# Three expert blocks instead of two in each late turn, and a new order of the work around them

## The chip, the cores and the metric

The kernel runs on one core of a Trainium2 chip. The metric is the device time of one execution in microseconds (us); lower is better. The core has five engines with instruction streams of their own: TensorE (PE in the profile), VectorE (DVE), ScalarE (ACT), GpSimd (POOL) and SyncE (SP). They meet only at semaphores, which an instruction waits for or raises. Each stream runs in the order in which it was written.

## The reference

An attention layer is followed by a mixture-of-experts layer, for 8 batches of 1,024 rows of 128 numbers, so 64 tiles of 128 rows. Cut to what matters here:

```python
h = _layernorm(x) * (1 + ca) + sa
x = x + ga * _L0_attn_ref(h, ...)            # 8 heads of 64, ends in a layer norm of out @ Wout
h = _layernorm(x) * (1 + cb) + sb
# the experts: each row goes to the one of 8 experts with the highest logit
logits = h @ router_w.T
expert_ids = argmax(softmax(logits))
out_e = square(relu(h @ expert_fc[e])) @ expert_proj[e].T
x = x + gb * out_e[expert_ids]
```

## The kernel before

**Two phases.** The main sweep runs over 64 turns (`M` = 0 to 63, eight steps `s` in each), one tile of attention per turn. A tile is finished some turns later: five turns on, its projected attention output `y_o` is normalized and added to the residual (`pay`, columns D to 2D), and six turns on the second normalized row (`pay`, columns 0 to D) is transposed for the router. After a group of four tiles the router's choices are made, and POOL scatters the rows into per-expert regions in DRAM (`rows_dram`, the tile `routed_rows`; `send_rows`). Then the experts work on those regions in 72 blocks of 128 rows (`NBLK` = 72).

**A block.** SP loads 128 rows (`load`); TensorE transposes them (`turn_rows`, L1197); ScalarE copies the transpose (`copy_hT`, L658); VectorE makes its low half (`split_hT`, L977); TensorE multiplies by `fc` in 16 matmuls (`up`, L1209 and L1211); ScalarE does relu and square (L663, L668); TensorE multiplies by `proj` in 8 matmuls (`down`, L1221); VectorE's `finish` copies the row numbers (L985), multiplies by the gate (L987) and adds the residual (L990); POOL's `finish` scatters the rows to the output (L471). An `expert_turn(j)` on an engine holds that engine's parts of several blocks at once: on TensorE `turn_rows(j+3)`, `up(j+2)`, `down(j)`; on ScalarE `copy_hT(j+3)`, relu and square of block j+2; on VectorE `split_hT(j+3)`, `finish(j)`. SP issues `load(j+6)`, which waits until VectorE has finished block j-2, because the input buffer holds eight blocks.

**Late turns.** After turn 63 the sweep goes on for seven more turns (`M - 64` = 0 to 6, called late turns 0 to 6 below) to bring the last tiles through the chain. In late turns 1 to 4 a chain of links runs once per turn: VectorE writes `pay` (L1022, needs POOL's `rs_3`), TensorE transposes it (L1262), ScalarE copies it and then `y_o` (L690, L694), VectorE takes the variance of `y_o` (L741 to L749), POOL raises it to the power -1/2 (L482, `rs_1`), VectorE scales and adds (L1059, L1066), takes the next variance (L741 to L749), POOL's second power (L543, `rs_3`), and VectorE writes the next `pay`. Late turns also hold expert blocks: `tail_turns(M, s)` names the blocks of a step, and all engines use it: two blocks a turn at steps 2 and 5, blocks 1 and 2 in late turn 1 up to 11 and 12 in late turn 6. Blocks 13 to 71 follow in a plain loop.

**Order on VectorE and POOL.** VectorE runs a step's chain link first and then the step's expert turn, whose `finish(j)` waits for TensorE's `down(j)` of the same step. POOL has a hand-written order in each turn: it scatters the block of step 2 first, then does `rs_1`, then sends the routed rows (late turns 2 and 3 send two tiles each, late turn 6 four), then scatters the block of step 5, then does `rs_3`.

**Where the blocks lie.** For blocks 0 to 43 the table of rows and experts (`early_map`) is known during the main sweep. For blocks 44 to 71 it needs the counts of all rows: `late_map` computes it in small pieces, one piece behind each `expert_turn` of the plain loop. Its second piece gives the ends of the eight regions (`fill_i`, semaphore `f_m2` at 3). SP reads these eight numbers into registers (L441) and writes one block of filler rows behind each region (L444), all eight in a row ahead of `load(36)`.

Of the kernel before, what the change touches and what calls it, by code (L numbers as in the profile page):

```python
# [14 lines left out]
P = 128  # L15
# [4 lines left out]
BR = 8  # L20
UP_AHEAD = 2
T_AHEAD = 3
LD_AHEAD = 6


def build(nc, x, norm_g, wq, wkv, wout, out_g, router, fc, proj, c, wmod, out):
# [4 lines left out]
    E, _, HID = fc.shape  # L31
    TB = N // P
    NT = NB * TB
    HT = TB // 2
# [12 lines left out]
    CAP = NTOK + P  # L47
    EARLY_G = 12
    J1 = 4 * (EARLY_G + 1) - E
    NBLK = NT + E - 1 + (-(NT + E - 1)) % BR  # L50
# [7 lines left out]
    with ExitStack() as ctx:  # L58
# [79 lines left out]
        filler = sb("filler", [P, W])  # L138
# [143 lines left out]
        def known(v, lo, hi):  # L282

            return not isinstance(v, int) or lo <= v < hi
# [18 lines left out]
        def after_last(b):  # L303

            return isinstance(b, int) and b == NB
# [32 lines left out]
        def tail_turns(M, s):  # L338

            if not isinstance(M, int) or M < NT:  # L340
                return ()
            if M == NT:
                return {1: (-3, -2), 4: (-1,), 6: (0,)}.get(s, ())
            return {n: (2 * (M - NT) - 1 + k,) for k, n in enumerate((2, 5))}.get(s, ())

        TAIL_LAST = 2 * (HT + 2)

        def stages(j, *parts):

# [7 lines left out]
        def _(sp):  # L357
# [77 lines left out]

            sweep(sp, macro)

            def fill_ends():

                sp.wait_ge(f_m2, FILL_STEPS)  # L440
                ends = nc.values_load_multi_w_load_instructions(  # L441
                    fill_i[0:1, :], engines=[mybir.EngineType.SP], min_val=0, max_val=E * CAP - P)[1]
                for e in range(E):
                    sp.dma_start(rows_dram[bass.ds(ends[e], P), :], filler[:]).then_inc(f_fill, 16)  # L444

            for j in range(TAIL_LAST + 1, NBLK):
                if j + LD_AHEAD == J1 - BR:
                    fill_ends()
                if j + LD_AHEAD == J1:
                    sp.wait_ge(f_m2, M2_STEPS)  # L450
                    for k in range(PR):
                        sp.wait_ge(s_sc[k], 16 * (NT // PR + 1))
                    sp.wait_ge(f_fill, 16 * E)
                stages(j, (load, LD_AHEAD))
# [4 lines left out]
        def _(pool):  # L459
# [20 lines left out]
            def rsqrt_1(i, both):  # L480
                wait(pool, s_v1, 3 * (i + 1))
                g.tensor_tensor(rs_1[:, both], ve_1[:, both], power[:, both], ALU.pow).then_inc(s_r1, 1)  # L482
# [25 lines left out]
            def finish_at(M, s):  # L508
                for j in tail_turns(M, s):
                    stages(j, (finish, 0))  # L510

            def macro(b, par, m):
                M = b * TB + m
                ta, t, r1 = M + 9, M + 8, M - 5
                if known(M - 1, 0, NT):
                    mm = (m - 1) % TB
                    sum_o(2 * M - 1, 1)
                if known(t, 0, NT):
                    rsqrt_qk(t)
                if known(M - 1, 0, NT):  # L520
                    norm_o(2 * M - 1, 1, mm // 4, 2 * (mm % 4) + 1, 0)
                finish_at(M, 2)
                both = cols(ta, r1)
                if both:
                    rsqrt_1(M + 9, both)
                if m % 4 in (2, 3) and known(M - 10, 0, NT) and not (after_last(b) and m == 6):
                    grp = group_of(b, m)
                    k0 = (m - 10) % PR if m % 4 == 2 else (m - 9) % PR
                    q0 = M - 10 if m % 4 == 2 else M - 9
                    for n in range(2):  # L530
                        send_rows(q0 + n, k0 + n, b, grp)
                if after_last(b) and m == 6:
                    for n in range(4):
                        send_rows(M - 10 + n, (m - 10) % PR + n, b, group_of(b, m))
                finish_at(M, 4)
                finish_at(M, 5)
                if known(M, 0, NT):
                    sum_o(2 * M, 0)
                    norm_o(2 * M, 0, m // 4, 2 * (m % 4),
                           0 if m % 4 else (8 * b + 4 * (m // 4 - 1)))  # L540
                if known(r1, 0, NT):
                    wait(pool, s_v2, 3 * (M + 10))
                    g.tensor_tensor(rs_3[:], zz[:, NQK + 1:NQK + 2], power[:, 0:1], ALU.pow).then_inc(s_r3, 1)  # L543
                finish_at(M, 6)
                if isinstance(b, int) and b == 0:
                    wait(pool, s_fw[m % 2], 16 * (m // 2 + 1))
                    g.tensor_tensor(halves(fc_sb[:, m, :])[:, :, 0], fc_sb[:, m, :], top(fc_sb[:, m, :]),
                                    ALU.subtract).then_inc(s_wlo, 1)
# [179 lines left out]
        def _(dve):  # L728
# [195 lines left out]
            def late_map(u):  # L924

                if u == 0:
                    dve.wait_ge(f_tot, 2)
                    v.tensor_copy(total[:], ps_m1[:, P:P + E]).then_inc(f_m2, 1)
                if u == 1:
                    dve.wait_ge(f_m2, 1)  # L930
                    v.tensor_tensor(fill_i[:], total[:], e_base[:], ALU.add)
                    v.tensor_scalar_add(total_i[:], total[:], float(P - 1)).then_inc(f_m2, 2)
                if u == 2:
                    dve.wait_ge(f_m2, 3)
                    v.tensor_scalar(total_i[:], total_i[:], 7, None, ALU.logical_shift_right).then_inc(f_m2, 1)
                if u == 3:
                    dve.wait_ge(f_m2, 4)
                    v.tensor_copy(nblk[:], total_i[:]).then_inc(f_m2, 1)
                    v.tensor_scalar(skip[:], skip[:], float(P), float(CAP), ALU.mult, ALU.add)
                    v.tensor_scalar(base_2[:, 0:J2], blk[:, 0:J2], done[:, 0:1], None, ALU.add)  # L940
                if u == 4:
                    dve.wait_ge(f_m2, 5)
                    v.tensor_tensor(nblk[:], nblk[:], done[:, 0:E], ALU.subtract).then_inc(f_m2, 1)
                if u == 5:
                    dve.wait_ge(f_m2, 6)
                    v.tensor_tensor(tri_n, tri[:], nblk[:].rearrange("p (o e) -> p o e", o=1).broadcast_to([P, E, E]),
                                    ALU.mult)
                    v.scalar_tensor_tensor(out=jump[:], in0=nblk[:], scalar=-float(P), in1=skip[:],
                                           op0=ALU.mult, op1=ALU.add).then_inc(f_m2, 1)
                if u == 6:  # L950
                    dve.wait_ge(f_m2, 7)
                    v.tensor_reduce(upto_e[:], tri_n, AX_X, ALU.add).then_inc(f_m2, 1)
                if u == 7:
                    dve.wait_ge(f_m2, 8)
                    v.tensor_tensor(past[:, :, 0:J2], over_e(J2), over_j(upto_e[:], J2), ALU.is_ge).then_inc(f_m2, 1)
                if u == 8:
                    dve.wait_ge(f_m2, 9)
                    v.tensor_tensor(past_j[:, :, 0:J2], past[:, :, 0:J2], over_j(jump[:], J2), ALU.mult).then_inc(f_m2, 1)
                if u == 9:
                    dve.wait_ge(f_m2, 10)  # L960
                    v.tensor_reduce(exp_f[:, aft], past[:, :, 0:J2].rearrange("p e j -> p j e"), AX_X, ALU.add)
                    v.tensor_reduce(row_f[:, aft], past_j[:, :, 0:J2].rearrange("p e j -> p j e"), AX_X, ALU.add
                                    ).then_inc(f_m2, 1)
                if u == 10:
                    dve.wait_ge(f_m2, 11)
                    v.tensor_scalar(exp_tab[:, aft], exp_f[:, aft], float(E - 1), float(2 * HID), ALU.min, ALU.mult
                                    ).then_inc(f_m2, 1)
                    v.scalar_tensor_tensor(out=row_f[:, aft], in0=base_2[:, 0:J2], scalar=float(P), in1=row_f[:, aft],
                                           op0=ALU.mult, op1=ALU.add).then_inc(f_m2, 1)
                if u == 11:  # L970
                    dve.wait_ge(f_m2, 13)
                    v.tensor_scalar(row_tab[:, aft], row_f[:, aft], float(E * CAP), None, ALU.min).then_inc(f_m2, 1)
# [22 lines left out]
            def macro(b, par, m):  # L995
# [6 lines left out]
                for s in range(NS):  # L1002
# [101 lines left out]
                                            ALU.is_equal).then_inc(s_ch, 1)  # L1104
                    if final(b) and 3 <= m < 6:
                        early_map(NS * (m - 3) + s - 4)
                    for j in tail_turns(M, s):
                        expert_turn(j)

            sweep(dve, macro)  # L1110
            for j in range(TAIL_LAST + 1, NBLK):
                expert_turn(j)
                late_map(j - TAIL_LAST - 1)

        @block.tensor
        def _(pe):
# [254 lines left out]
```

## Time and profile before

| | before |
|---|---|
| median of 3 runs | 1382.97 us (1382.95 to 1383.97) |
| the profiled execution's own time | 1384.77 us |
| its span, first to last instruction | 1382.9 us |
| mean granted TensorE clock | 0.988 of full |
| busy: TensorE, VectorE, ScalarE, POOL | 94%, 84%, 66%, 58% of the span |

The profile is of one execution. A line gives the start of an instruction on the chip in us from the span's start, its duration, its engine, the kernel line, and what it writes and reads. The granted clock is 1.00 at 2.4 GHz; a stretch with a mean below that had some time at the other level, 1.2 GHz. Some buffers share memory: the blocks' input appears as `q_T`, the relu and square tiles as `probs`, `y_g` as `sq`, and `y_fin` as `qkv`.

### The profile page before, as it was taken

To read this page: it belongs to the slowest core of one execution; us is meant where nothing else is said; L and a number is where in the kernel's file an instruction comes from. 1 tells how busy PE (TensorE), PEld (TensorE's weight loads), DVE (VectorE), ACT (ScalarE), POOL (GpSimd) and SP (SyncE) were. 2 spreads that over 40 slices of the span, in tenths; PEclk is the share of its full clock that TensorE was granted. 3 is DMA by queue.
4 is the path that set the end of the run, shared out by engine and by line. 5 is a ranking of instruction groups with operands and counts; after the bars stand their busy time and mean duration, and the time that the engine had idled before them with its cause. 6 is when DMAs were issued, how large, how long until landed. Compare 5 with 4: busy or idle time off the path is not lost.

```text
span 1382.9 us, 38121 instructions
## 1 busy us (share of the span) xinstructions
PE 1295.5 (94%) x13443; PEld 981.9 (71%) x13443; DVE 1163.7 (84%) x2658; ACT 909.4 (66%) x1574; POOL 798.9 (58%) x664
## 2 busy tenths in 40 slices
PE   4489999999999999999999999999999999769997
PEld 1156677777777777777777777777777777669897
DVE  4669999999999999999999999999999898435343
ACT  2456677777777777777777777777776666436564
POOL 2444465666666666666666666666665546335344
PEclk9999999999999999999999999999999999989999
DMA  2232221112211112221111222111121002125542
GB/s 58 55 75 59 58 63 38 48 44 44 49 48 44 43 50 47 44 43 48 48 45 43 45 48 49 42 45 47 45 39 38 21 21 70 49 75 154 155 126 62
DMA packets 137929, 76.87 MB, mean 56 GB/s; under 512 B 93673, under 2 KB 131326, under 8 KB 137744
## 3 DMA queue, kind: packets, MB, share of 16 engines
q1 hardware_dynamic: 131088, 57.32, 18.8%
q0 software_dynamic: 6656, 17.12, 3.5%
q8 instruction: 112, 1.84, 0.6%
q14 instruction: 73, 0.60, 0.2%
HBM read 34.70 MB, written 19.25 MB: 39 GB/s over the span
## 4 chain that ended last, share of the span: by engine, by line
PE 59%; DVE 20%; issue 10%; POOL 4%; ACT 3%; DMA 1%; SPq 1%; DVEq 0%; POOLq 0%; ACTq 0%
PE ps_s L1147 19%; PE ps_o L1329 10%; PE ps_o L1332 10%; DVE rest L1008 7%; PE ps_s L1221 5%; PE ps_m L1157 4%; PE ps_s L1209 3%; PE ps_m L1253 2%; PE ps_s L1211 2%; POOL rq L486 2%; DVE qs L802 2%; DVE ss L779 1%; ACT sq L616 1%; DVE qn L788 1%; PE ps_m L1297 1%
## 5 line engine op out<-in xcount | busy, mean ns | idle before, releaser
L639 ACT ACTIVATE probs<-ps_s 128x1024 f32<-128x1024 f32 x512 | 524.4, 1024 | 220.8 <-PE ps_s L1147 220.3
L1008 DVE TENSOR_TENSOR rest<-probs 128x1024 bf16<-128x1024 f32 x512 | 639.4, 1251 | 3.5 <-ACT probs L639 3.1
L1147 PE MATMUL ps_s<-q_T,k_T 128*128 128x512 f16 x2048 | 527.8, 380 | 5.4 <-DMA q_T<-qs 3.9
L1329 PE MATMUL ps_o<-v_hl,probs 128*128 128x129 bf16 x4096 | 520.7, 220 | 8.9 <-DVE rest L1008 5.0
L1332 PE MATMUL ps_o<-v_hl,rest 128*128 128x129 bf16 x4096 | 520.1, 220 | 0.0
L1329 PEld LDWEIGHTS ps_o<-v_hl,probs 128*128 128x128 bf16 x4096 | 398.8, 98 | 90.5 <-DVE rest L1008 26.7
L1332 PEld LDWEIGHTS ps_o<-v_hl,rest 128*128 128x128 bf16 x4096 | 401.0, 98 | 50.4 <-issue 0.3
L491 POOL TENSOR_TENSOR o_sum<-o_raw 128x256 f32<-128x256 f32 x128 | 141.2, 1103 | 261.0 <-ACT o_raw L685 260.3
L1147 PEld LDWEIGHTS ps_s<-q_T,k_T 128*128 128x128 f16 x2048 | 192.4, 100 | 131.2 <-DMA q_T<-qs 4.4
L486 POOL TENSOR_TENSOR rq<-zz,power 128x10 f32<-128x10 f32 x64 | 178.7, 2793 | 54.7 <-DVE zz L781 54.7
L471 POOL DMA_INDIRECT routed_rows<-pay,dest_i x64 | 100.9, 1576 | 54.3 <-issue 53.3
L497 POOL TENSOR_TENSOR o_all<-o_sum,o_rin 128x256 f32<-128x256 f32 x128 | 127.5, 996 | 5.7
L471 POOL DMA_INDIRECT out_dram<-qkv,tok_i x72 | 71.3, 990 | 101.9 <-DVE qkv L990 97.5
L543 POOL TENSOR_TENSOR rs<-zz,power 128x1 f32<-128x1 f32 x64 | 78.3, 1224 | 70.9 <-DVE zz L749 69.7
L482 POOL TENSOR_TENSOR rs<-ve,power 128x2 f32<-128x2 f32 (+1 forms) x78 | 84.7, 1086 | 26.9 <-DVE ve L749 26.4
L1221 PE MATMUL ps_s<-pj_T,probs 128*128 x576 | 85.2, 294 | 0.1
L1209 PE MATMUL ps_s<-hT,fc_sb 128*128 128x128 bf16 x576 | 80.8, 230 | 3.0 <-DVE hT_lo L977 2.9
L1211 PE MATMUL ps_s<-hT_lo,fc_sb 128*128 128x128 bf16 x576 | 80.4, 225 | 0.0
L1157 PE MATMUL ps_m<-wq_sb,hT_a 128*128 128x512 f32 x128 | 77.1, 687 | 2.8 <-ACT hT_a L600 2.8
L607 ACT COPY qkv<-ps_m 128x512 f32<-128x512 f32 x64 | 37.5, 586 | 62.4 <-PE ps_m L1157 62.4
L1221 PEld LDWEIGHTS ps_s<-pj_T,probs 128*128 128x128 f32 x576 | 74.2, 202 | 3.3 <-issue 2.3
L685 ACT COPY o_raw<-ps_o 128x516 f32<-128x516 f32 x128 | 74.6, 583 | 2.7 <-PE ps_o L1332 2.7
(173 smaller groups left out, 1592.4 us busy)
## 6 DMA issues: line engine op xcount, KB each, us to landing
q_T<-routed_rows SPq DMA_DIRECT2D x72, 194.0 KB, 2.5
x_in<-in_L_attn_x_dram SPq DMA_DIRECT2D x64, 64.0 KB, 2.4
x_res<-in_L_attn_x_dram SPq DMA_DIRECT2D x64, 64.0 KB, 2.1
pay<-mod_rows SPq DMA_DIRECT2D x64, 64.0 KB, 3.2
pj_in<-n_L_ffn_expert_proj_dram SPq DMA_DIRECT2D x8, 256.0 KB, 4.0
fc_sb<-in_L_ffn_expert_fc_dram SPq DMA_DIRECT2D x8, 256.0 KB, 3.4
routed_rows<-filler SPq DMA_DIRECT2D x8, 194.0 KB, 3.1
rows_f<-mod_rows SPq DMA_DIRECT2D x8, 192.0 KB, 3.6
```

The lines of the kernel that those rows point to most:

```text
L471: return g.indirect_dma_start(dst, bass.IndirectOffsetOnAxis(ap=idx, axis=0), src, None, **bounds)
L486: g.tensor_tensor(rq[:], zz[:, 0:NQK + 1], power[:, 0:NQK + 1], ALU.pow).then_inc(s_rq, 1)
L491: g.tensor_tensor(o_sum[:], o_raw[:, um, :, 0:DH], o_raw[:, um, :, DH:2 * DH], ALU.add).then_inc(s_osum, 1)
L497: g.tensor_tensor(o_all[:, uh, :, hh * DH:(hh + 1) * DH], o_sum[:], o_rin[:, um, :].rearrange("p (t o) -> p t o", o=1).broadcast_to([P, HT ...
L639: a.activation(probs[:, k % RING, :], ps_s[:, k % 2, :, :].rearrange("p k n -> p (k n)"), ACT.Exp).then_inc(s_exp, 1)
L1008: v.tensor_tensor(rest[:, s % RING, :], pr, top(pr), ALU.subtract).then_inc(s_rest, 1)
L1147: last = te.matmul(ps_s[:, s2 % 2, jc, :], k_T[:, kp, part, ch * P:(ch + 1) * P], q_T[:, kp, half, h, :], start=(part == 0), stop=(part == 1))
L1157: te.matmul(ps_m0[:, 0:INNER], hT_a[:], wq_sb[:], start=True, stop=True).then_inc(s_jq, 1)
L1209: te.matmul(ps_s[:, 0, j % 2, c4 * P:(c4 + 1) * P], wc, top(hT[:, j % 2, :]), start=(n == 0), stop=False)
L1221: last = te.matmul(ps_s[:, 1, j % 2, 0:D], act2[:, j % 2, c4 * P:(c4 + 1) * P], wd[:, c4 * D:(c4 + 1) * D], start=(c4 == 0), stop=(c4 == H ...
L1329: te.matmul(o, top(probs[:, s1 % RING, :])[:, cols_], vv, start=(jj == 0 and jc == 0 and it % 2 == 0), stop=False, skip_group_check=True)
L1332: last = te.matmul(o, rest[:, s1 % RING, cols_], vv, start=False, stop=(jj == 3 and jc == 1), skip_group_check=True)
```

## The change

Four things differ. (1) `tail_turns` gives three blocks to each of late turns 1 to 6, at steps 2, 4 and 6, so the late turns end with block 18 and the plain loop begins with block 19. (2) VectorE gets an order of its own, `vector_turns`: its expert turns stand at steps 0, 3 and 5, each behind the chain link of that step, and the one at step 0 is that of the block that the other engines have at step 6 of the turn before. (3) POOL does `rs_1` ahead of the scatter of step 2, and `rs_3` ahead of the scatters of steps 4 and 6. (4) SP waits for the ends of the regions and reads them before the first load of the plain loop, and then writes one filler block ahead of each of the loads 25 to 32.

```diff
             if M == NT:
                 return {1: (-3, -2), 4: (-1,), 6: (0,)}.get(s, ())
-            return {n: (2 * (M - NT) - 1 + k,) for k, n in enumerate((2, 5))}.get(s, ())
-        TAIL_LAST = 2 * (HT + 2)
+            return {n: (3 * (M - NT) - 2 + k,) for k, n in enumerate((2, 4, 6))}.get(s, ())
+        TAIL_LAST = 3 * (HT + 2)
+        def vector_turns(M, s):
+            if not isinstance(M, int) or M < NT:
+                return ()
+            if M == NT:
+                return {1: (-3, -2), 4: (-1,)}.get(s, ())
+            return {n: (3 * (M - NT) - 3 + k,) for k, n in enumerate((0, 3, 5))}.get(s, ())
...
-            def fill_ends():
-                sp.wait_ge(f_m2, FILL_STEPS)
-                ends = nc.values_load_multi_w_load_instructions(
-                    fill_i[0:1, :], engines=[mybir.EngineType.SP], min_val=0, max_val=E * CAP - P)[1]
-                for e in range(E):
+            sp.wait_ge(f_m2, FILL_STEPS)
+            ends = nc.values_load_multi_w_load_instructions(
+                fill_i[0:1, :], engines=[mybir.EngineType.SP], min_val=0, max_val=E * CAP - P)[1]
+            for j in range(TAIL_LAST + 1, NBLK):
+                e = j - TAIL_LAST - 1
+                if e < E:
                     sp.dma_start(rows_dram[bass.ds(ends[e], P), :], filler[:]).then_inc(f_fill, 16)
-            for j in range(TAIL_LAST + 1, NBLK):
-                if j + LD_AHEAD == J1 - BR:
-                    fill_ends()
...
-                finish_at(M, 2)
                 both = cols(ta, r1)
                 if both:
                     rsqrt_1(M + 9, both)
+                finish_at(M, 2)
...
-                finish_at(M, 4)
-                finish_at(M, 5)
                 if known(M, 0, NT):
                     sum_o(2 * M, 0)
...
                     g.tensor_tensor(rs_3[:], zz[:, NQK + 1:NQK + 2], power[:, 0:1], ALU.pow).then_inc(s_r3, 1)
+                finish_at(M, 4)
                 finish_at(M, 6)
...
-                    for j in tail_turns(M, s):
+                    for j in vector_turns(M, s):
                         expert_turn(j)
             sweep(dve, macro)
-            for j in range(TAIL_LAST + 1, NBLK):
+            for j in range(TAIL_LAST, NBLK):
                 expert_turn(j)
-                late_map(j - TAIL_LAST - 1)
+                late_map(j - TAIL_LAST)
```

## Rows read from the trace of the kernel before

**Rows 1.** Busy time of each engine in a stretch; then granted clock, DMA share, GB/s.

```profile
1225.00:1237.00 12.00, 7.03 (x53) 6.62 (x53) 4.02 (x20) 3.28 (x9) 3.22 (x4) 0.76 0.25 73
1237.00:1248.00 11.00, 10.50 (x110) 10.06 (x111) 5.07 (x26) 5.29 (x13) 2.99 (x3) 0.84 0.22 57
1280.00:1301.00 21.00, 18.06 (x191) 17.43 (x189) 7.12 (x31) 10.49 (x23) 7.20 (x8) 0.84 0.59 179
```

**Rows 2.** Waits, 1190 to 1238 us: total us, times, longest.

```profile
POOL out_dram L471 <- DVE qkv L990: 28.9, 7, 6.4
```

**Rows 3.** Chain that ended last, late turns: start us, us, engine, line.

```profile
1191.62 0.30 PE ps_m L1262
...
1224.89 0.36 DVE pay L1022
...
1230.02 0.30 DVE qkv L990
...
1231.21 1.04 POOL out_dram L471
1232.27 0.59 POOL rs L482
...
1236.31 0.58 POOL rs L543
1236.98 0.36 DVE pay L1022
1237.48 0.30 PE ps_m L1262
```

**Rows 4.** VectorE in order of time: variances, gate products of blocks 14 and 18.

```profile
1226.99 0.15 DVE L749 TENSOR_SCALAR ve<-mv 128x1 f32<-128x1 f32 x1
...
1235.27 0.15 DVE L749 TENSOR_SCALAR zz<-mv 128x1 f32<-128x1 f32 x1
...
1252.61 0.29 DVE L987 TENSOR_TENSOR sq<-ps_s,q_T 128x128 f32<-128x128 f32 x1 [1.17 <-PE ps_s L1221]
...
1253.22 0.17 DVE L932 TENSOR_SCALAR total_i<-total 128x8 int32<-128x8 f32 x1
...
1260.98 0.29 DVE L987 TENSOR_TENSOR sq<-ps_s,q_T 128x128 f32<-128x128 f32 x1 [1.23 <-PE ps_s L1221]
```

**Rows 5.** Chain, plain loop: two blocks' down products, one after the other.

```profile
1364.71 0.95 PE ps_s L1221 x8
1366.68 0.95 PE ps_s L1221 x8
```

**Rows 6.** TensorE in order of time: output projection and attention transposes, once a turn.

```profile
1195.27 0.63 PE L1297 MATMUL ps_m<-ident,o_all 128*128 128x128 f32 x4 [0.76 <-issue]
...
1199.64 1.16 PE L1253 MATMUL ps_m<-wout_sb,oT 128*128 128x128 f32 x8 [1.25 <-ACT oT L711]
```

**Rows 7.** POOL in order of time: three powers and scatters' pieces.

```profile
1176.64 1.50 POOL L543 TENSOR_TENSOR rs<-zz,power 128x1 f32<-128x1 f32 x1 [0.33 <-DVE zz L749]
...
1187.60 0.55 POOL L543 TENSOR_TENSOR rs<-zz,power 128x1 f32<-128x1 f32 x1 [2.06 <-DVE zz L749]
...
1208.25 1.11 POOL L471 DMA_INDIRECT routed_rows<-pay,dest_i  x1 [0.19 <-issue]
1209.67 0.96 POOL L471 DMA_INDIRECT routed_rows<-pay,dest_i  x1 [0.30 <-DVE qkv L990]
```

**Rows 8.** Chain around SP's fills: product of block 27, SP, then TensorE.

```profile
1279.86 0.30 DVE sq L987
...
1281.63 0.54 SPq L441
...
1284.70 0.36 SPq L444
...
1289.36 0.34 SPq L397
...
1292.94 0.47 PE ps_o L1197
...
1298.85 1.14 PE ps_s L1221 x8
```

## The prediction

> **What bounds the kernel now.** I read the busy time by stretches first, then the waits of the late turns, then the chain that ended last, then each engine in order of time. In the main sweep TensorE is full, and the change touches nothing there, so only the end counts. In the stretch of late turn 4 TensorE is busy 7.03 of 12.00 us at a granted clock of 0.76, so part of it ran at 1.2 GHz [rows 1]. What holds it is a chain. From one `pay` to the next is 1236.98 - 1224.89 = 12.09 us [rows 3]. The variance for `rs_1` was there at 1227.14, 2.25 us after the turn's `pay` began [rows 4], but POOL did the power at 1232.27 [rows 3], since it stood first in line behind the scatter of a block that VectorE only finished at 1230.32 (`y_fin`, on the page `qkv`). That is POOL's longest wait in these turns: 28.9 us in 7 waits [rows 2]. A scatter that waited costs 1232.27 - 1230.32 = 1.95 us of POOL before the power: about 0.9 us of issue, and 1.04 us of work [rows 3]. The second power is less hurt: its variance was there at 1235.42 [rows 4], the power at 1236.31 [rows 3], so 0.9 us.
>
> The plain loop is TensorE alone: one block every 1366.68 - 1364.71 = 1.97 us [rows 5]. I take 1.99, because every fourth block also reads offsets (estimate: last `down` at about 1372.5 us, some 37 blocks behind the end of block 34 at 1299.99 [rows 8]).
>
> A hole lies at 1280 to 1301 (18.06 us busy of 21.00, clock 0.84 [rows 1]). SP reads eight registers from 1281.63, starts the first fill at 1284.70, and gets to `load(36)` at 1289.36; TensorE can transpose it at 1292.94, 3.58 us later [rows 8]. From block 27's product (1279.86) to the end of block 34's (1298.85 + 1.14 = 1299.99) are 20.1 us for 7 blocks, which are worth 7 x 1.99 = 13.9. The hole costs 6.2 us; some 3 us of that are idle, and the rest is half clock behind it.
>
> **Powers ahead of scatters, VectorE's blocks behind the links (edits 2 and 3).** `rs_1` no longer waits for the block of its own step. What stays in front of it is the scatter of the last block of the turn before, which VectorE now finishes at step 0, right behind `pay`. By about 1.4 us after `pay` that block is ready, then 1.95 us for the scatter: `rs_1` runs some 3.3 us into the turn, against 2.3 for its variance, so about 1 us late; before, it ran 1232.27 - 1224.89 = 7.4 us in [rows 3]. The next links still wait on VectorE behind `finish` of the block of step 2, hence on TensorE's `up` and `down` of about 2 us, so the scaling starts 4.2 to 4.8 us into the turn. Then come a `split`, the `finish` of the block of step 4 (another 2 us of TensorE), the variance (about 0.8 us), the power (0.55 us alone [rows 7]) and `pay`: some 7.5 to 8.5 us in all. No instruction is added or dropped; all scatters remain.
>
> **Three blocks a turn (edit 1).** TensorE's work in a turn: three blocks at 1.99 = 5.97, the projection 1.16, the transposes 0.63 [rows 5, 6], and about 0.3 for the transpose of `pay` and the logits: 8.1 us. This is as long as the chain above, and TensorE has hardly any gap, so I expect the clock to stay at 2.4 GHz. Turns 2 and 3 also send two tiles, and these sends stand ahead of `rs_3`: the finished block at about 4 us, scatter 1.95, two sends at 1209.67 - 1208.25 = 1.42 each [rows 7], the power 0.6, which puts `pay` near 9.4. Turn 1 has the choice chain of five small VectorE instructions (estimate 1.1 us) ahead of `pay`. Walking the four turns I get 8.9, 8.9, 8.7 and 7.3 to 8.6; I take 8.9 for each, 35.6 in all. Late turns 5 and 6 have no chain: 2 x (5.97 + 0.3) = 12.5. From the transpose of `pay` in turn 1 to block 18's product that is 48.1 us. Before it was 1260.98 - 1191.62 = 69.4 [rows 3, 4], for the same 18 blocks. Gain: 21.3. In turn 0, VectorE no longer waits for block 0 ahead of `pay`; TensorE is then still busy with that block, so only 0.6 us of it comes through. Sum: 21.9. I take off 1 us for semaphore steps that my walk leaves out: 20.9. The bounds: 8.1 us in each turn (TensorE alone) adds 3.2; turns as long as before (1237.48 - 1191.62 = 45.9 us for four [rows 3]) take 10.3 away.
>
> **A rule on the port.** The power took 0.55 us in late turn 0 and 1.50 us at 1176.64, while the main sweep's long VectorE subtraction ran [rows 7]; here VectorE gets busier around the powers. The Trainium skill (SBUF — State Buffer, section "Who interferes with whom") says that a VectorE instruction with two SBUF inputs and a GpSimd instruction that reads SBUF exclude each other for the whole instruction. The trace agrees: 0.55 alone, 1.50 beside such an instruction. By that rule the change would make the powers slower. As a price from rows: the instructions near a power now last about 0.3 us (`sq`, 0.29 [rows 4]), so 0.3 us for each of 8 powers, 2.4 us, if every one meets one; 7.6 us if each took 1.50 [rows 7]. I take nothing, as TensorE covers it where the chain has slack, and keep 7.6 as the bound.
>
> **Fills one by one (edit 4).** The hole at block 36 goes: +6.2. But SP's wait for the ends now stands ahead of `load(25)`, and with it everything behind on SP's queue. The ends come from the second piece of `late_map`, behind VectorE's `finish(19)`. Before, the same piece ended at 1253.39, 0.8 us after its block's product began at 1252.61 [rows 4]. Then 3.07 us to the first fill (1284.70 - 1281.63), 0.6 for it and its issue, and 3.58 for the load until TensorE can use it [rows 8]: 8.1 us after block 19's product. TensorE wants these rows at the start of its turn 22, two blocks (3.98 us) after that product. So it stands idle 4.1 us, longer than the 3 us of before, and I give the half clock behind it the same 3.1 us: -7.2 in all. The next loads come every 1.3 us or so and are not late again. Edit 4 is worth 6.2 - 7.2 = -1.0; I take -1.2, as the first fills can take longer to issue. The bounds: the idle is covered, +6.2; without loss of clock, +2.1.
>
> **Sum.** 20.9 - 1.2 = 19.7 us. On the profiled execution: 1384.77 - 19.7 = 1365.1 us (its span is 1382.9, the rest lies outside and stays). The median of before is 1.8 below that execution, so for the runs: 1382.97 - 19.7 = 1363.3 us.
>
> **The rivals.**
> (a) The chain still sets the turn: powers slowed on the port, or semaphore steps and sends add up, so that the late turns last as before and only the third block is free. Gain 21.9 - 10.3 - 1.2 - about 1 = 9.4, thus 1373.6. For it: the bound of 7.6 us on the powers. Against it: `rs_1` alone comes forward by 4 us a turn. 0.15.
> (b) The hole goes and no new one opens: 1363.3 - 7.4 = 1355.9. For it: loads had slack of several blocks. Against it: the sum of 8.1 against 3.98 us. 0.12.
> (c) Slower: the third block goes into the chain in series. Since VectorE is one stream, a `finish` that waits for TensorE holds the link behind it, whose `split` TensorE then needs for the next `up`. If each turn grew by a block and a scatter (1.99 + 1.95 = 3.9 us), four turns would cost 15.8 against 4 x 1.99 = 8.0 saved in the loop, and with edit 4's 1.2 the time is 1392. It decides once a turn takes over 45.9 / 4 + 1.99 - 0.3 = 13.2 us. Against it: each `split` that TensorE needs stands ahead of the `finish` that waits. 0.05.
> (d) No visible change, as gains and the new hole cancel: 0.03.
>
> **How the numbers follow.** The forecast has 0.65 (about 1358 to 1369). The range goes to 1355.5 to take in most of (b), and to 1372.5, for the part of (a) where turns are a little shorter than before. A difference under 0.2% (2.8 us) can't be told from none. Faster 0.92, same 0.03, slower 0.05.
>
> **What would show it.** Right: from one `pay` to the next 8 to 9.5 us in late turns 1 to 4 at a clock near 1.00; the power L482 3 to 4 us after `pay`; block 18's product near 1239; no hole at 1290, but one of about 4 us some two blocks after block 19, ahead of the transpose of block 25, with the fills' register reads in front of it. Wrong: turns over 11 us, a clock well under 1.00 in the late turns, powers at 1.5 us, or no hole behind block 21.

## The result and the profile after

The changed kernel takes 1362.99 us (median of 4 runs, 1362.36 to 1363.42); the kernel before, run beside it, 1383.47. The ratio is 0.9851, with a 95% interval of 0.9835 to 0.9866. That is 20.5 us less; 19.7 less were forecast.

The profiled execution has a span of 1361.6 us. It starts its last part 1.34 us later than that of before (VectorE's `t_f` of late turn 0 at 1178.97 against 1177.63), where the two kernels do the same work; so the end is worth 21.3 + 1.34 = 22.6 us between these two executions.

Busy time by stretches of the changed kernel (TensorE, weight load, VectorE, ScalarE, POOL; then granted clock, DMA share, GB/s):

```profile
1200.00:1210.00 10.00, 9.44 (x101) 8.43 (x102) 5.92 (x31) 5.75 (x14) 6.85 (x8) 1.00 0.48 135
1210.00:1220.00 10.00, 8.74 (x99) 8.13 (x98) 5.14 (x24) 5.25 (x14) 6.97 (x9) 1.00 0.52 138
...
1240.00:1250.00 10.00, 6.54 (x72) 6.04 (x71) 3.51 (x19) 4.15 (x9) 6.33 (x7) 0.88 0.54 169
1250.00:1260.00 10.00, 10.00 (x103) 9.87 (x102) 3.88 (x19) 5.37 (x12) 2.91 (x3) 0.78 0.72 194
...
1280.00:1350.00 70.00, 70.00 (x855) 66.85 (x855) 31.74 (x135) 47.20 (x102) 33.12 (x35) 1.00 0.42 116
```

The same for late turns 2 and 3 of the kernel before:

```profile
1202.00:1213.00 11.00, 6.95 (x70) 5.93 (x70) 4.99 (x27) 3.85 (x10) 5.29 (x6) 1.00 0.29 81
1213.00:1225.00 12.00, 8.40 (x65) 7.33 (x65) 3.86 (x19) 3.85 (x10) 5.29 (x6) 0.82 0.28 91
```

From 1200 to 1220, which is most of late turns 2 and 3 and half of turn 4, TensorE is now busy 18.2 of 20 us at a clock of 1.00. Before, it was busy 6.95 of 11 us in late turn 2 at a clock of 1.00, 8.40 of 12 in turn 3 at 0.82, and 7.03 of 12 in turn 4 at 0.76 [rows 1]. The hole of 1280 to 1301 [rows 1] is gone, and one at 1240 to 1260 has opened.

POOL in order of time, late turn 2 of the changed kernel:

```profile
1199.85 0.98 POOL L476 DMA_INDIRECT out_dram<-qkv,tok_i  x1 [1.31 <-DVE qkv L994]
1200.83 0.60 POOL L487 TENSOR_TENSOR rs<-ve,power 128x1 f32<-128x1 f32 x1
1202.67 1.04 POOL L476 DMA_INDIRECT out_dram<-qkv,tok_i  x1 [1.24 <-DVE qkv L994]
1204.07 0.96 POOL L476 DMA_INDIRECT routed_rows<-pay,dest_i  x1 [0.37 <-issue]
1205.34 0.96 POOL L476 DMA_INDIRECT routed_rows<-pay,dest_i  x1 [0.30 <-issue]
1206.32 0.58 POOL L546 TENSOR_TENSOR rs<-zz,power 128x1 f32<-128x1 f32 x1
```

VectorE in order of time: `pay` of turns 2 to 4, the variance for the second power of turn 2, and the gate product of block 18:

```profile
1197.78 0.34 DVE L1026 SCALAR_TENSOR_TENSOR pay<-t_f,rs,rows_f 128x128 f32<-128x128 f32 x1
...
1205.03 0.15 DVE L753 TENSOR_SCALAR zz<-mv 128x1 f32<-128x1 f32 x1
...
1207.00 0.40 DVE L1026 SCALAR_TENSOR_TENSOR pay<-t_f,rs,rows_f 128x128 f32<-128x128 f32 x1 [1.56 <-POOL rs L546]
...
1216.20 0.41 DVE L1026 SCALAR_TENSOR_TENSOR pay<-t_f,rs,rows_f 128x128 f32<-128x128 f32 x1 [2.04 <-POOL rs L546]
...
1238.81 0.29 DVE L991 TENSOR_TENSOR sq<-ps_s,q_T 128x128 f32<-128x128 f32 x1 [1.40 <-PE ps_s L1225]
```

The same turn of the kernel before, `pay` and the first power:

```profile
1201.68 0.35 DVE L1022 SCALAR_TENSOR_TENSOR pay<-t_f,rs,rows_f 128x128 f32<-128x128 f32 x1 [0.66 <-POOL rs L543]
...
1207.49 0.58 POOL L482 TENSOR_TENSOR rs<-ve,power 128x1 f32<-128x1 f32 x1
```

The first power runs 1200.83 - 1197.78 = 3.05 us behind `pay`; before, it was 1207.49 - 1201.68 = 5.81 us behind in this turn, and 7.4 us in turn 4 [rows 3]. A scatter still stands in front of it, that of the last block of the turn before. The second power waits for the two sends: its variance is there at 1205.18, the power starts at 1206.32, and VectorE stands 1.56 and 2.04 us before the `pay` that it releases. From one `pay` to the next the four turns take 8.16, 9.22, 9.20 and 7.91 us, against 10.56, 10.96, 12.25 and 12.09 before, with a block more in each.

TensorE in order of time, the transposes of `pay` in turns 1 and 4:

```profile
1190.85 0.27 PE L1266 MATMUL ps_m<-ident,pay 128*128 128x128 f32 x1
...
1216.76 0.30 PE L1266 MATMUL ps_m<-ident,pay 128*128 128x128 f32 x1 [0.94 <-DVE pay L1026]
```

POOL's wait for finished blocks, its largest in these turns, has gone down from 28.9 us in all, 6.4 at most [rows 2], to 10.6 in all, 2.2 at most:

```profile
POOL out_dram L476 <- DVE qkv L994: 10.6, 8, 2.2
```

The chain around SP's first fill (the register reads, the fill, the load of block 25, and some loads later that of block 31), and then VectorE and TensorE in order of time (products of blocks 19, 21 and 22; the transpose of block 25):

```profile
1241.72 0.54 SPq L447
...
1244.46 0.36 SPq L453
...
1245.61 0.34 SPq L406
...
1257.31 6.20 DMA q_T<-routed_rows
```

```profile
1240.89 0.29 DVE L991 TENSOR_TENSOR sq<-ps_s,q_T 128x128 f32<-128x128 f32 x1 [0.84 <-PE ps_s L1225]
...
1244.82 0.29 DVE L991 TENSOR_TENSOR sq<-ps_s,q_T 128x128 f32<-128x128 f32 x1 [0.36 <-PE ps_s L1225]
...
1252.45 0.29 DVE L991 TENSOR_TENSOR sq<-ps_s,q_T 128x128 f32<-128x128 f32 x1 [3.26 <-PE ps_s L1225]
```

```profile
1248.03 0.47 PE L1201 MATMUL ps_o<-ident,q_T 128*128 128x128 f32 x1 [3.25 <-DMA q_T<-routed_rows]
...
1250.39 2.02 PE L1225 MATMUL ps_s<-pj_T,probs 128*128 x8
1252.21 0.42 PE L1201 MATMUL ps_o<-ident,q_T 128*128 128x128 f32 x1
```

TensorE stands 3.25 us for block 25's rows, and works the next block at 1.2 GHz (its `down` takes 2.02 us, against about 1.1 at full clock). From block 21's product to block 22's are 1252.45 - 1244.82 = 7.63 us, against 2.39 in the kernel before (every fourth step is longer than the usual 1.97), and the next one comes 0.9 us later still: 6.2 us. Of these 0.3 come back at block 24, and 0.7 are lost at block 28, where the load of block 31 took 6.20 us to land. The lead over the kernel before, block by block, was 22.2 us at block 18, fell to 15.6 by block 28, and rose to 21.3 when the old kernel fell into its own hole (5.8 us at blocks 33 and 34).

### The profile page after: what moved, and what is told of

Read it like the earlier page. It is cut to its first block, busy times and chain, and to the rows that moved or that the text cites. A ratio compares the mean times of both kernels' runs of the same rounds, so it can differ in the third digit from the quotient of the medians.

```text
span 1361.6 us, 38121 instructions
## 1 busy us (share of the span) xinstructions
PE 1286.7 (95%) x13443; PEld 974.5 (72%) x13443; DVE 1163.1 (85%) x2658; ACT 909.0 (67%) x1574; POOL 798.3 (59%) x664
## 4 chain that ended last, share of the span: by engine, by line
PE 59%; DVE 20%; issue 10%; POOL 4%; ACT 3%; DMA 2%; SPq 1%; DVEq 0%; POOLq 0%; ACTq 0%
PE ps_s L1151 19%; PE ps_o L1333 10%; PE ps_o L1336 10%; DVE rest L1012 8%; PE ps_s L1225 4%; PE ps_m L1161 4%; PE ps_m L1257 3%; PE ps_s L1213 2%; POOL rq L491 2%; PE ps_s L1215 2%; DVE qs L806 2%; DVE ss L783 1%; DVE qn L792 1%; PE ps_m L1301 1%; ACT sq L620 1%
## 5 line engine op out<-in xcount | busy, mean ns | idle before, releaser
L1225 PE MATMUL ps_s<-pj_T,probs 128*128 x576 | 81.8, 286 | 0.2
L1213 PE MATMUL ps_s<-hT,fc_sb 128*128 128x128 bf16 x576 | 77.3, 225 | 3.6 <-DVE hT_lo L981 2.9
L1215 PE MATMUL ps_s<-hT_lo,fc_sb 128*128 128x128 bf16 x576 | 76.9, 220 | 0.0
L1225 PEld LDWEIGHTS ps_s<-pj_T,probs 128*128 128x128 f32 x576 | 70.7, 193 | 3.4 <-issue 2.6
```

Of the source, the lines that this page charges most:

```text
L1213: te.matmul(ps_s[:, 0, j % 2, c4 * P:(c4 + 1) * P], wc, top(hT[:, j % 2, :]), start=(n == 0), stop=False)
L1225: last = te.matmul(ps_s[:, 1, j % 2, 0:D], act2[:, j % 2, c4 * P:(c4 + 1) * P], wd[:, c4 * D:(c4 + 1) * D], start=(c4 == 0), stop=(c4 == H ...
```

## The experiments

All were timed against the kernel before on the same chip; each ratio is of that comparison. Gate products are those of VectorE (L987 of before); `late part` is the time from `t_f` of late turn 0 to block 18's product, `loop` from there to block 71's. In the two profiles above the late part is 83.35 and 59.84 us, the loop 112.56 and 113.48. The median of the kernel before was 1383.47 us beside the changed kernel, 1384.57 beside experiments 1 to 4 and 1385.05 beside 5 to 7, so a difference of medians across these groups can be off by 1 to 1.6 us; the ratios are given with it.

**1. Edit 4 undone.** The changed kernel with the eight fills in a row again.

```diff
-            sp.wait_ge(f_m2, FILL_STEPS)
-            ends = ...
             for j in range(TAIL_LAST + 1, NBLK):
-                e = j - TAIL_LAST - 1
-                if e < E:
-                    sp.dma_start(rows_dram[bass.ds(ends[e], P), :], filler[:])...
+                if j + LD_AHEAD == J1 - BR:
+                    fill_ends()
```

> The changed kernel with edit 4 alone undone: all eight fills in a row ahead of load(36) again. Theory (edit 4 trades one hole for another of about the same size): the hole of 6.6 us behind block 21 goes and that of 6.1 us behind block 32 comes back, so 1362 us, within 1.5 us of the changed kernel's 1363.0. Rival (the single fills are a gain in themselves): slower by 4 to 6 us, 1367 to 1369.

Measured: 1361.39 us, ratio 0.9841 (0.9827 to 0.9854); the changed kernel has 0.9851 (0.9835 to 0.9866). The loop takes 111.43 us, 2.05 less than in the changed kernel. The step from block 32's product to block 33's is 6.25 us, and that from 21 to 22 is 1.91. So the hole goes back to its old place, and edit 4 is no gain. How much it costs, one pair of profiles does not tell: the loop takes 112.56, 111.43, 111.88 and 112.62 us in the four profiles with the old fills (before, experiments 1, 3 and 4), and 113.48, 113.20 and 112.52 in the three with edit 4 (the changed kernel, experiments 5 and 6). The means differ by 0.9 us. The medians (1.6 us) and the ratios (1.4 us, with intervals that overlap) point the same way.

**2. The wait later on SP's queue.** The changed kernel, with the ends read and the first fill written ahead of `load(28)` instead of `load(25)`.

```diff
-            sp.wait_ge(f_m2, FILL_STEPS)
-            ends = nc.values_load_multi_w_load_instructions(...)[1]
+            FILL_AT = TAIL_LAST + 4
             for j in range(TAIL_LAST + 1, NBLK):
-                e = j - TAIL_LAST - 1
-                if e < E:
+                if j == FILL_AT:
+                    sp.wait_ge(f_m2, FILL_STEPS)
+                    ends = nc.values_load_multi_w_load_instructions(...)[1]
+                e = j - FILL_AT
+                if 0 <= e < E:
```

> The changed kernel, where SP waits for the ends and reads them only ahead of load(28), three blocks later, and writes its fills one by one ahead of loads 28 to 35. Theory (the wait stands too early on SP's queue, the fills themselves are cheap): no hole behind block 21 and none behind block 24, so 6 to 7 us less, 1356 us. Rival (the register reads and the fills take SP too long wherever they stand, or their traffic slows the loads): the hole moves to block 28 and the time stays at 1362 to 1364.

Measured: 1358.45 us, ratio 0.9812 (0.9797 to 0.9827). The loop takes 108.04 us, 5.44 less than in the changed kernel. There is no hole left. What remains is a slow stretch at blocks 26 and 27: the two steps take 5.36 us, where the other profiles have 4.17 to 4.43. The waits of that stretch name no load for TensorE:

```profile
PE ps_s L1214 <- issue: 0.5, 1, 0.5
```

So the single fills are cheap where the queue has time for them, and the forecast of 6 to 7 us was right in its mechanism and 1 to 2 us too large (5.4 in the loop, 4.5 by the medians). What `issue` hides there stays open; in experiment 7, with the same fills, these steps take 4.29 us, so the fills alone do not bring it about.

**3. Three blocks alone.** The kernel before with only `tail_turns` and `TAIL_LAST` changed.

```diff
-            return {n: (2 * (M - NT) - 1 + k,) for k, n in enumerate((2, 5))}.get(s, ())
-        TAIL_LAST = 2 * (HT + 2)
+            return {n: (3 * (M - NT) - 2 + k,) for k, n in enumerate((2, 4, 6))}.get(s, ())
+        TAIL_LAST = 3 * (HT + 2)
```

> The kernel before with edit 1 alone: three blocks in each late turn, the orders of VectorE and POOL and the fills as before. Theory (both edits are needed, the old order keeps the turn long): turns of 10.5 to 11.5 us, the third block free in TensorE's idle time, 1372 to 1376 us. Rival (the third block goes into the chain in series): turns over 13 us, 1383 or more. Rival (the order is worth nothing once TensorE has three blocks): 1362.

Measured: 1373.92 us, ratio 0.9927 (0.9912 to 0.9942). From `pay` to `pay` 11.43, 11.01, 10.93 and 11.04 us. Busy time in the first two of four stretches of these turns:

```profile
1192.00:1203.00 11.00, 8.69 (x90) 7.61 (x90) 5.34 (x27) 5.15 (x13) 4.42 (x6) 1.00 0.30 84
1203.00:1214.00 11.00, 8.88 (x95) 7.71 (x95) 5.92 (x30) 5.15 (x13) 6.09 (x7) 1.00 0.31 94
```

The third block is free: the four turns take 44.4 us, and 45.9 before, although TensorE has more to do in each (8.7 of 11 us busy). The clock is 1.00 in all four stretches, where before it was 0.82 and 0.76 in turns 3 and 4. This is what rival (a) describes, for which 1373.6 was worked out. It also speaks against rival (c): a third block does not go into the chain in series, even in the old order.

**4. The order alone.** The kernel before with edits 2 and 3, two blocks a turn (VectorE's blocks 2k-2 and 2k-1 at steps 0 and 3 of turn k), old fills.

```diff
...
-                    for j in tail_turns(M, s):
+                    for j in vector_turns(M, s):
...
-                finish_at(M, 2)
                 ...
                     rsqrt_1(M + 9, both)
+                finish_at(M, 2)
...
-                finish_at(M, 4)
-                finish_at(M, 5)
...
+                finish_at(M, 5)
                 finish_at(M, 6)
...
```

> The kernel before with edits 2 and 3 alone: POOL's powers ahead of the scatters, VectorE's blocks behind the links, but two blocks a turn and the old fills. Theory: turns of about 6.6 us without sends and 9 with them, some 32 us for the four, so four more blocks (7.9 us) stand in the plain loop and 1.8 come back: 1368 us, up to 1371 if TensorE's idle time lowers its clock. Rival (the third block makes the gain): 1376 or more. Rival (the order makes all of it): 1362 or less.

Measured: 1369.73 us, ratio 0.9898 (0.9883 to 0.9913). From `pay` to `pay` 6.75, 11.11, 8.99 and 6.51 us, 33.4 in all, against 32 forecast; in turn 2 `y_o` came late (VectorE waited 2.37 us for it), which the forecast did not have. The order alone takes 14 to 15 us off, the third block alone 10 to 11, both with the old fills 22 to 23 (experiment 1; the lower figures by the ratios, the higher by the medians). So the two gains nearly add: the order shortens the turn, and the third block fills what is left free in it.

**5. VectorE's order undone.** The changed kernel with VectorE's blocks at steps 2, 4 and 6.

```diff
-                    for j in vector_turns(M, s):
+                    for j in tail_turns(M, s):
...
+            late_map(0)
-            for j in range(TAIL_LAST, NBLK):
+            for j in range(TAIL_LAST + 1, NBLK):
```

> The changed kernel with VectorE's own order undone: VectorE has its blocks at steps 2, 4 and 6 as the other engines have. Theory (what counts on VectorE is only that the last block of a turn no longer stands ahead of the next pay): pay comes about 0.5 us later than the output projection that hides it, in turns without sends at least, so 1 to 4 us more, 1364 to 1367. Rival (VectorE's order is half of the gain of the late turns): 1370 or more. Rival (it does nothing): 1363.

Measured: 1366.93 us, ratio 0.9873 (0.9858 to 0.9888). That is 3.9 us more than the changed kernel by the medians and 3.0 by the ratios, whose intervals just overlap. From `pay` to `pay`, turn 0 first, 12.51, 9.67, 9.47, 9.31 and 8.67 us; with VectorE's own order 10.04, 8.16, 9.22, 9.20 and 7.91. Part of that difference is the clock, which fell here (a mean of 0.57 from 1188 to 1192 us) and not in the profile of the changed kernel. Beside experiment 1, in whose profile it fell too (0.78), the late part is 64.62 - 61.24 = 3.4 us longer, and 2.2 us of it lie in turn 1 (9.67 against 7.51 us from one transpose of `pay` to the next). VectorE in order of time, late turn 0 into turn 1 of this kernel:

```profile
1188.13 0.15 DVE L753 TENSOR_SCALAR zz<-mv 128x1 f32<-128x1 f32 x1
...
1190.65 0.29 DVE L991 TENSOR_TENSOR sq<-ps_s,q_T 128x128 f32<-128x128 f32 x1 [2.08 <-PE ps_s L1226]
...
1191.57 0.35 DVE L1026 SCALAR_TENSOR_TENSOR pay<-t_f,rs,rows_f 128x128 f32<-128x128 f32 x1
```

The variance is there at 1188.28, but the product of block 0 stands ahead of `pay` and waits 2.08 us for TensorE, which is at 1.2 GHz there. In the turns that send rows little is lost, as the power is late there anyway.

**6. POOL's order undone.** The changed kernel with the scatter of step 2 ahead of the first power and that of step 4 ahead of the second.

```diff
+                finish_at(M, 2)
                 both = cols(ta, r1)
                 if both:
                     rsqrt_1(M + 9, both)
-                finish_at(M, 2)
...
+                finish_at(M, 4)
                 if known(M, 0, NT):
                     sum_o(2 * M, 0)
...
-                finish_at(M, 4)
                 finish_at(M, 6)
```

> The changed kernel with POOL's order undone: the scatter of step 2 ahead of the first power, that of step 4 ahead of the second. Theory (the powers were late because of the scatters): the first power comes 6 to 7 us behind pay instead of 3, turns of 11 to 12 us, about 12 us more in all, 1372 to 1378. Rival (with three blocks TensorE sets the turn, so POOL's order matters little): 1363 to 1366.

Measured: 1372.01 us, ratio 0.9913 (0.9898 to 0.9928). From `pay` to `pay` 12.12, 11.02, 11.01 and 10.81 us. POOL in order of time, late turn 2 of this kernel, whose `pay` is at 1200.49:

```profile
1202.58 1.15 POOL L476 DMA_INDIRECT out_dram<-qkv,tok_i  x1 [2.19 <-DVE qkv L994]
1205.37 0.97 POOL L476 DMA_INDIRECT out_dram<-qkv,tok_i  x1 [1.65 <-DVE qkv L994]
1206.36 0.58 POOL L487 TENSOR_TENSOR rs<-ve,power 128x1 f32<-128x1 f32 x1
```

The first power is 5.9 us behind `pay`, as in this turn of the kernel before. POOL's order is worth 9.0 us (1372.01 - 1362.99; 8.6 by the ratios), VectorE's 3 to 4. Without POOL's, VectorE's order and edit 4 leave the kernel within 2 us of where the third block alone has it.

**7. Later fills, and one send behind the second power.** Experiment 2, with the second send of late turns 2 and 3 moved.

```diff
-                    for n in range(2):
+                    for n in range(1 if after_last(b) else 2):
                         send_rows(q0 + n, k0 + n, b, grp)
...
                     g.tensor_tensor(rs_3[:], ..., ALU.pow).then_inc(s_r3, 1)
+                if after_last(b) and m in (2, 3):
+                    send_rows(q0 + 1, k0 + 1, b, grp)
                 finish_at(M, 4)
```

> The later fills, and in late turns 2 and 3 the second of the two sends moved behind the second power. Theory (in these two turns the sends hold the power, VectorE waits 1.56 and 2.04 us for it and TensorE some 0.3 and 1.3 us): 1 to 1.6 us less than with the later fills alone, about 1355 if those give 1356. Rival (the send then delays the first power of the next turn by as much): no difference to the later fills.

Measured: 1355.07 us, ratio 0.9790 (0.9777 to 0.9804), the fastest of all. Against experiment 2 that is 3.4 us less (3.0 by the ratios), where 1 to 1.6 were expected. From `pay` to `pay` 8.15, 8.14, 7.88 and 7.98 us; the two turns with sends took 9.23 and 9.21 in experiment 2, so the moved sends give 2.4 us. The loop is 0.8 us shorter too (107.26 against 108.04), without the slow stretch at blocks 26 and 27. POOL in order of time, late turn 2 of this kernel:

```profile
1204.25 0.96 POOL L477 DMA_INDIRECT routed_rows<-pay,dest_i  x1 [0.38 <-issue]
1205.44 0.60 POOL L547 TENSOR_TENSOR rs<-zz,power 128x1 f32<-128x1 f32 x1 [0.23 <-DVE zz L756]
1206.39 1.04 POOL L477 DMA_INDIRECT routed_rows<-pay,dest_i  x1 [0.35 <-issue]
```

The power now waits for its variance (0.23 us, VectorE) and not for a send. All four turns are at about 8.0 us, as short as the 8.1 that was worked out for TensorE alone.

## Why the prediction was right

**The late turns.** The working gave 48.1 us from the transpose of `pay` in turn 1 to block 18's product. It took 1238.81 - 1190.85 = 47.96. Inside that sum two terms were mis-sized and cancel. The four turns took 33.8 us from one transpose of `pay` to the next, not 35.6. Turn 1 is 7.5 and not 8.9: the choice chain, counted with 1.1 us, ran beside the second power and kept `pay` back by some 0.4 us only. Turns 2 and 3 took 9.2, near the 9.4 that the sum of their links had given and above the 8.9 that was taken. Late turns 5 and 6 took 14.2 us and not 12.5: blocks of 2.06 to 2.70 us instead of 1.99 and a margin. The account for that term was only TensorE's work; TensorE is shown busy in 14.04 of these 14.20 us, and what stretched its blocks stays open. That the two errors cancel is luck. The 7.4 us from `pay` to the first power was that of turn 4; in turns 1 and 2 of the kernel before it was 5.8. A smaller slip changes nothing: the estimate of the loop's pace gives (1372.5 - 1299.99) / 37 = 1.96 us as it is written, and from product to product the kernel before has 1.99, as was taken.

In turn 0 the working counted 0.6 us. From `t_f` of that turn's start to the transpose of `pay` in turn 1, 13.99 us became 11.88, so 2.1 less. Most of this is the clock. In the profile of before, turn 0 has a stretch at 1.2 GHz and a mean clock of 0.87 from 1178 to 1191; in the profile after, the clock is 1.00 there. In experiment 1, where it fell too, the same way takes 13.27 us, 0.7 less than before: what was counted.

The other 1.4 us belong to the execution, not to the change. Experiments 1 and 7 have the same code in these turns as the changed kernel up to `pay` of turn 2, and differ among themselves, stretch by stretch (experiment 1, then experiment 7):

```profile
1188.00:1192.00 4.00, 4.00 (x38) 3.99 (x37) 1.61 (x8) 1.83 (x5) 0.46 (x2) 0.78 0.28 67
```

```profile
1188.00:1192.00 4.00, 3.85 (x47) 3.73 (x48) 2.13 (x12) 1.83 (x5) 0.64 (x2) 1.00 0.34 89
```

From `pay` to `pay`, turn 1 took 9.53 us in the first and 8.15 in the second. So about 1.4 us of a single profile's late part are such luck, and the late part's gain of 23.5 us between the two profiles is some 22 without it, against 20.9 forecast.

**The powers.** Shown by experiment 6: with the scatters ahead again, the time rises by 9.0 us, and the first power goes from 3.05 to 5.9 us behind `pay`. The bound on their price was not needed: the powers of late turns 1 to 4 took 0.57 to 0.60 us, and 0.57 to 0.62 before. The exclusion of the Trainium skill's page (SBUF — State Buffer, section "Who interferes with whom") showed no cost, but was hardly put to the test. Five of the eight powers ran beside no VectorE instruction with two SBUF inputs (`sq`, which the working took for one, reads `ps_s` from PSUM), and the other three beside ones of 0.19 to 0.34 us only.

**VectorE's order.** The prediction held it right that `pay` would no longer wait for a block; it counted it with POOL's order in one walk. Alone it is worth 3 to 4 us (experiment 5), most of it in turn 1.

**The third block.** It was costed as free in TensorE's idle time as long as the chain is longer. Experiment 3 shows that by itself (10 to 11 us at turns no longer than before). Under the new order it is the difference between experiments 4 and 1, some 8 us.

**Edit 4.** Forecast at -1.2 us, 6.2 gained and 7.2 lost or a little more. The hole moved from block 33 to block 22, as forecast, with the wait named. The old hole was worth 5.8 us against the changed kernel, and the new one cost 6.5 with what follows it. From block 19's product to the transpose of block 25 it took 1248.03 - 1240.89 = 7.1 us, not 8.1: the register reads took 2.74 us and not 3.07, and from the first fill to the transpose were 3.57 and not 4.2. The idle time was 3.25 and not 4.1 us, and the half clock behind it cost about 2.9, near the 3.1 of the working. That the next loads are not late again was wrong: 0.7 us were lost at block 28. Over the seven profiles with one or the other the net is about 1 us (experiment 1), and experiment 2 shows that it was the place of the wait.

**The rivals.** (a) is what the third block alone does (1373.92); the changed kernel's turns of 7.9 to 9.2 us rule it out. (b) was out by the position of SP's wait; experiment 2 is what it takes to come near it. (c) fell with experiment 3, and (d) with the 20.5 us measured.

## What to carry to other kernels

Where several engines wait for each other once per turn, look at what stands ahead of each link of that chain on its own engine: here a scatter ahead of a 0.6 us power cost far more than the power, and moving it cost nothing. Then fill the bound engine's idle time with independent work: the second gain lives on what the first leaves free, and here that was enough for the two nearly to add (14 to 15 and 10 to 11 us alone, 22 to 23 together). And count a queue from its wait on: eight transfers split one by one still stalled about as long as before, because the wait in front of them had moved ahead of a load that was nearer to its use.

## What was not expected of the hardware

The same instructions of TensorE, with the same gaps in late turn 0 (the last of them 1.6 us in all nine profiles), ran on at 2.4 GHz in some executions and fell to 1.2 GHz in or behind that gap in others. From 1188 to 1192 us the clock is 1.00 in the changed kernel and experiments 4 and 7, and 0.57 to 0.78 in the kernel before and experiments 1, 2, 3, 5 and 6. The three that kept it came to that turn latest (`t_f` at 1178.76 to 1179.22 us, the others at 1177.46 to 1178.45); what decides was not tested. This moved about 1.4 us between single profiles, so one pair of them does not price a stage to better than that.
